# Strips of the second attention's probabilities: from two DMA queues to three, the third one ScalarE's

## What was changed

A pair's 16 strips, of 32 partitions each, were issued by SP (source rows a = 0, 1) and GpSimd (a = 2, 3), eight each. Now SP issues the first six, ScalarE the next four and GpSimd the last six. ScalarE's issues have a semaphore of their own per buffer. They stand in its list in the third double step after the pair's first, behind the first exponential of that step and ahead of the copy of V (in the steps that have one), the copy of the turned tiles and the other three exponentials. There ScalarE waits for the same two events as the other two engines. Whoever waits for a crossing waits for three semaphores.

```diff
-        SPLIT = STRIPS // 2
-        CROSS, CROSS_SW = 16 * STRIPS * SPLIT, 16 * STRIPS * (STRIPS - SPLIT)
+        ALL = [(a, m) for a in range(STRIPS) for m in range(STRIPS)]
+        BY_SP, BY_ACT, BY_POOL = ALL[0:6], ALL[6:10], ALL[10:16]
+        CROSS, CROSS_ACT, CROSS_SW = 16 * len(BY_SP), 16 * len(BY_ACT), 16 * len(BY_POOL)
+        crossed_act = [sem(f"crossed_act{n}") for n in two]
         crossed_sw = [sem(f"crossed_sw{n}") for n in two]
...
             eng.wait_ge(crossed_in[n % 2], CROSS * times)
+            eng.wait_ge(crossed_act[n % 2], CROSS_ACT * times)
             eng.wait_ge(crossed_sw[n % 2], CROSS_SW * times)
...
-                for a in range(SPLIT):
-                    for m in range(STRIPS):
-                        sp.dma_start(strip_to(n, a, m), strip_from(n, a, m)).then_inc(crossed_in[n % 2], 16)
+                for a, m in BY_SP:
+                    sp.dma_start(strip_to(n, a, m), strip_from(n, a, m)).then_inc(crossed_in[n % 2], 16)
...
-                for a in range(SPLIT, STRIPS):
-                    for m in range(STRIPS):
-                        pool.dma_start(strip_to(n, a, m), strip_from(n, a, m)).then_inc(crossed_sw[n % 2], 16)
+                for a, m in BY_POOL:
+                    pool.dma_start(strip_to(n, a, m), strip_from(n, a, m)).then_inc(crossed_sw[n % 2], 16)
...
+            def cross(b, n):
+
+                wait(act, blocked, b, WIDTH * (n + 1))
+                since(act, av_done, b, n - 1)
+                act.sem_inc(g["passed_act"], 1)
+                for a, m in BY_ACT:
+                    act.dma_start(strip_to(n, a, m), strip_from(n, a, m)).then_inc(crossed_act[n % 2], 16)
+
...
                             if 0 <= d < ND:
                                 exps(e, 2 * d, 0)
+                        for e, d in at:
+                            if d % 2 == 1 and 0 <= d - 3 < ND:
+                                cross(e, (d - 3) // 2)
                     for e, d in at:
                         extra(e, d, part)
```

## The program it belongs to

```python
x = x + _L0_attn_b_ref(_layernorm(x, axis=-1), Wq, Wk, Wv, Wo, rel_bias_table)
...
q = (hidden_states @ Wq).reshape(B, S, H, dh)      # k, v likewise
scores = jnp.einsum('bqhd,bkhd->bhqk', q, k) * scale + position_bias
probs = jax.nn.softmax(scores, axis=-1)
ctx = jnp.einsum('bhqk,bkhd->bqhd', probs, v).reshape(B, S, H * dh)
attn_output = ctx @ Wo
```

## The kernel as it stood

| | |
|---|---|
| median of 3 runs | 1529.11 us (1521.05 to 1529.42) |
| the profiled execution's time | 1519.78 us |
| its span | 1518.0 us |
| TensorE matmuls busy | 1248.3 us, 82% |
| VectorE busy | 933.9 us, 62% |
| ScalarE busy | 871.5 us, 57% |
| GpSimd busy | 507.5 us, 33% |
| attention B, 900 to 1000 us: TensorE, VectorE, ScalarE, GpSimd | 94.26, 81.36, 62.26, 40.92 us of 100 |

### Its profile

One profiled execution on the slowest core, in us unless ns is written; L12 is line 12 of the kernel. 1 busy time (PEld: TensorE's weight loads), 2 busy tenths in 40 slices (PEclk: granted clock), 3 DMA queues, 4 the chain that ended last, 5 costly groups with the idle time before them and its releaser, 6 DMA issues. The chain is left out here.

```text
span 1518.0 us, 22437 instructions
## 1 busy us (share of the span) xinstructions
PE 1248.3 (82%) x6711; PEld 632.0 (42%) x6711; DVE 933.9 (62%) x2823; ACT 871.5 (57%) x1716; POOL 507.5 (33%) x787
## 2 busy tenths in 40 slices
PE   2888888887729399999999998999999999997193
PEld 1333333232217234454454544544544544544162
DVE  5446546552311188789788698798798688685110
ACT  1887777775404176666656576566566567562041
POOL 2002221122226323323533433343334235324245
PEclk7999999996659699999999999999999999999597
DMA  6275665437039246666756666575565565565162
GB/s 164 82 195 125 169 171 148 137 97 134 8 99 331 49 98 150 161 142 154 168 117 147 162 154 149 132 165 135 142 164 129 129 153 144 116 145 146 33 139 25
DMA packets 138040, 205.25 MB, mean 135 GB/s; under 512 B 35406, under 2 KB 80413, under 8 KB 137920
## 3 DMA queue, kind: packets, MB, share of 16 engines
q1 hardware_dynamic: 109952, 146.01, 37.9%
q0 software_dynamic: 27392, 56.76, 17.4%
q10 hardware_dynamic: 576, 1.05, 0.2%
HBM read 61.75 MB, written 46.58 MB: 71 GB/s over the span
## 5 line engine op out<-in xcount | busy, mean ns | idle before, releaser
L1480 ACT ACTIVATE tile<-tile,low 128x512 f32<-128x512 f32 x512 | 363.8, 714 | 269.1 <-DVE low L1567 267.8
L1267 POOL DMA_DIRECT2D crossed<-blocks x512 | 252.1, 501 | 533.1 <-DVE blocks L1580 483.1
L1567 DVE CUSTOM_DVE_ANT_0 tile<-s_ps,bias 128x512 f32<-128x512 f32 x512 | 330.5, 682 | 46.1 <-PE s_ps L1344 35.5
L599 ACT ACTIVATE probs_a<-score_ps,gbound 128x1024 f32<-128x1024 f32 x256 | 268.7, 1113 | 111.3 <-PE score_ps L845 111.2
L1344 PE MATMUL s_ps<-kT,qT 64*128 64x512 f32 x1024 | 268.7, 632 | 23.8 <-DVE low L1567 22.1
L1580 DVE STREAM_TRANSPOSE blocks<-tile 128x512 f32<-128x512 f32 x384 | 256.7, 694 | 0.0
L1364 PE MATMUL o_psb<-crossed,v_b 128*64 128x512 f32 x512 | 236.4, 605 | 15.6 <-DMA crossed<-blocks 15.4
L336 POOL DMA_INDIRECT slots<-rows_r,slot_r x128 | 126.2, 986 | 85.3 <-DVE slot_r L279 45.4
L859 PE MATMUL o_ps<-probs_a,v_ext 128*32 128x512 f32 x1024 | 150.9, 665 | 0.7 <-ACT probs_a L599 0.7
L1344 PEld LDWEIGHTS s_ps<-kT,qT 64*128 64x128 f32 x1024 | 85.8, 187 | 140.0 <-issue 79.8
L845 PE MATMUL score_ps<-q_stack,k_stack 32*128 32x512 f32 x512 | 99.3, 540 | 39.8 <-ACT probs_a L599 25.2
(11 more groups left out here) (159 smaller groups left out, 1617.5 us busy)
## 6 DMA issues: line engine op xcount, KB each, us to landing
crossed<-blocks SPq DMA_DIRECT2D x512, 96.0 KB
crossed<-blocks POOLq DMA_DIRECT2D x512, 96.0 KB, 3.6
inv_row<-inv_rows SPq DMA_DIRECT2D x128, 128.0 KB, 4.2
q_parts<-parts SPq DMA_DIRECT2D x32, 256.0 KB, 3.8
k_stack<-k_parts SPq DMA_DIRECT2D x32, 256.0 KB, 3.9
q_stack<-q_parts SPq DMA_DIRECT2D x32, 256.0 KB, 4.8
bias_skew<-bias_rows SPq DMA_DIRECT2D x8, 1024.0 KB
w_f<-in_w SPq DMA_DIRECT2D x32, 256.0 KB, 5.5
```

What stands on the lines that cost most here:

```text
L599: nc.scalar.activation(probs[q % 2][:, c % 4 // 2, pair:pair + 2, :].rearrange("p h t -> p (h t)"), score_ps[c % 2][:, :], ACT.Exp, bias=g ...
L1267: pool.dma_start(strip_to(n, a, m), strip_from(n, a, m)).then_inc(crossed_sw[n % 2], 16)
L1480: nc.scalar.activation(tile[(b * NS + k) % RING][s][:, :], tile[(b * NS + k) % RING][s][:, :], ACT.Exp, bias=low[n % 2][:, s, i:i + 1], sc ...
L1567: nc.vector.tensor_tensor_reduce(out=tile[(b * NS + k) % RING][s][:, :], in0=s_ps[k % 2][s][:, :], in1=bias[:, h, off:off + S], scale=1.0, ...
```

## A guess before measuring

TensorE was taken to set the pace, delayed by ScalarE's late exponentials: 58 us lost, about 13 us of crossing waits returned, so +45 us on 1529. Predicted 1572 us, 8 times in 10 between 1526 and 1612.

## Timing with the edit

The edit cost 3.7% of the run time.

The kernel with the change took 1580.99 us (median of 10, 1571.18 to 1586.37) against 1523.67 us before (median of 10, 1516.34 to 1531.86): a ratio of 1.0368, 95% interval 1.0332 to 1.0403. The profiled execution took 1580.34 us, its span is 1578.6 us, 60.6 us over the span before.

What follows compares the result with a forecast made beforehand.

Steps and rivals of the forecast that it cites:

- TensorE sets the pace, and an earlier landing returns at most 13 to 15 us: From 700 to 1300 us TensorE is busy 93 to 95 us per 100; crossing waits, 13.5 to 15.4 us, cap the gain.
- Four issues cost ScalarE about 2.4 us: In ScalarE's list behind the step's first exponential, four issues take about 2.4 us, some 155 us over 64 pairs.
- The third exponential then comes 1.0 us after TensorE wants it, 0.9 us a pair, 58 us in all: Exponential making the turned tile ends 1.0 us late, 0.5 us without a V copy; mean 0.9 over 64 pairs, 58 us.

## Afterwards

### Why the time came out in the range while most of its sum was wrong

**Main cause.** At the turn from one batch to the next, the four strip issues stand in ScalarE's list ahead of its copy of xT, and one odd double step later ahead of its copy of V, and TensorE, which works in order, stands still until each is done: it needs xT as an operand, and the copy of V empties the PSUM tile of its next product. Four issues take ScalarE 2.6 us (median of 64 groups). With ScalarE issuing strips only in those 14 double steps the kernel took 1562.89 us against 1525.43 before, a ratio of 1.0263; with it issuing strips everywhere but there, 1526.52 us, 1.0028. The whole change is at 1.0368. In the traces, attention B is 56.4 us longer. The matmuls behind the 14 waits (two at each of seven turns) come 29.9 us later in sum, and matmuls that ran in part at 1.2 GHz add 24.7 us, nearly all of it behind these waits. The rest almost cancels: 8.5 us more for the tile that TensorE transposes itself (the turned tile), 9.0 us less ahead of the product with V, where the crossings are awaited, and 2.3 us in all else.

**"TensorE sets the pace, and an earlier landing returns at most 13 to 15 us."** Right: over the whole stage it returned 9.0 us. The wait for crossings in the window from 700 to 1400 us fell from 13.5 to 2.2 us. The gain need not be due to an earlier landing: with plain ScalarE work at the turn and every strip issued as before, it still fell to 5.2 us, as a late TensorE finds its strips there.

**"Four issues cost ScalarE about 2.4 us."** Right as a price (617 ns each, median). But V's copy was only 1.73 us later, not 2.2, since the first issue ran under the exponential ahead of it, 0.11 us after that one's start.

**"The third exponential then comes 1.0 us after TensorE wants it, 0.9 us a pair, 58 us in all."** This step failed. The turned tile added 8.5 us over the whole stage, 0.13 us a pair. The exponential is 1.7 us later, where the forecast took 2.2, and the slack was not 1.2 but about 1.6 us: I had taken the weight load at 1016.6 us for the moment of need, where the matmul began at 1017.04 and TensorE still had the projection ahead of it to run. In the same step after the change the matmul began 0.15 us later behind that projection than before. Two errors of half a microsecond, on a difference of two numbers that were nearly equal, made a term of 58 us out of one of 8.5. With all 64 groups of issues moved behind the step's first copy, the exponentials came another microsecond later, and the same wait did add 31.7 us (1551.52 us in all): the mechanism exists, past its slack.

**What was left out.** I read one ordinary step and multiplied by 64. In 14 of the 64 the work behind the issues is another: at the turn of a batch, TensorE already waited 1.42 us for xT's copy in the kernel before, so there was no slack; behind the issues it waited 4.26 us. With eight small ScalarE copies (2.25 us) in that place and no DMA at all, the kernel took 1564.97 us, ratio 1.0266: ScalarE's time ahead of the copies is enough for the loss at the turn, without a third queue, another landing or more crowding of transfers.

**The clock.** The forecast had no term for it. Ahead of each of the 14 waits TensorE was at 2.4 GHz, and 13 of them were followed by a stretch at 1.2 GHz, which began within the wait or up to 1.6 us behind it. Over 958 to 966 us, behind and within a wait of 4.26 us, the granted clock was 0.57 of full, and it was 0.57 again over 979 to 983 us, behind a wait of 2.11 us; eight score matmuls took 3.32 us there and 1.99 us ahead of it. The stage spent 75.1 us at 1.2 GHz, 61 of them behind these waits, and 20.5 before. All three kernels with the longer waits have it (64.9 to 75.1 us), and both without them have the 20.5 us of before; there, too, some waits of 1.9 to 2.3 us for xT were followed by a stretch. This is what the Trainium skill describes in "TensorE: Matmul & The Clock Gate", section "HAM oscillation — how this bites in real kernels": a long enough wait between bursts of matmuls puts the array back to half clock, and the next burst starts slow. The traces agree for 13 of the 14 waits, with a ScalarE wait where the page has one for a DMA.

**The total.** 1572 us was forecast, in a range of 1526 to 1612 (58 lost and 13 returned on 1529 make 1574); 1580.99 was measured. That the two lie 9 us apart is luck: a term of 58 us that was really 8.5 stood in for two, of 29.9 and 24.7 us, that were missing. The direction rested on the right fact (issues in a compute engine's list delay what stands behind them), the amount on the wrong step.

**Open.** The two partial kernels, 1.0028 and 1.0263, together fall 0.8% short of 1.0368, a little more than their intervals allow. In the traces of attention B alone they add 11.9 and 39.7 us, 51.6 against 56.4. The crossings alone make more than that gap. TensorE waited 15.4 us for them in all before; without the issues at the turn 6.8 of it comes back, with them alone 11.5, but with the whole change only 9.0, as the same wait can't be returned twice. The other terms make up about 4.5 us of it. The rest of the 0.8% lies outside attention B or in the noise, and no run here tells which.

### What to carry to other kernels

A DMA issued by a compute engine is work in that engine's list, here 0.6 us each, and its price is set by what stands behind it and by how soon that is wanted: look at every kind of step in which it will stand, the turn of the outer loop above all, and not at an ordinary one times the count. Where TensorE already waits on a copy, nothing should be put ahead of that copy; here such waits were paid twice, 29.9 us in the waits and 22.3 us in slow matmuls behind them. The Trainium skill ("DMA: Bandwidth & Descriptors", section "Issuing engines are not separate DMA queues") says that spreading the issues over engines only saves the sequencer's issue time. The trace agrees: SP and GpSimd, both with time to spare, issued six strips of a pair in place of eight, and ScalarE paid 617 ns (median) for each of its four.

### What the runs showed of the hardware

- Issues of DMA can run under the ScalarE instruction ahead of them: the first began 0.1 us after the exponential's start (median of 64) and lasted 0.52 us, within its 0.72 us. The three behind it took 2.05 us.
- TensorE's 14 waits at the turns, 1.9 to 4.8 us long, were followed by 61 us at 1.2 GHz, and the matmuls there took 22.3 us more, on top of the waits. One wait of 1.9 us was followed by none, and in the kernel before three waits of 1.9 us were followed by one each.
- Eight chained ScalarE copies of 128x64 took 2.25 us.
